# Macaron block on one core: the attention steps move out of a stage of their own and into the slots of the feed-forward pipeline

## The edit

The two feed-forward stages become one run of 8 batches, 64 heads and 256 slots (`SLOTS`). The attention has no list of steps of its own: from slot 50 (`FIRST_PAIR`) to 177 each slot carries two row-maximum steps, and 9 slots later (59 to 186, `LAG` 18 steps) the two turned steps, with the gathering products in every second slot. The last small attention product is in slot 191. `beside(t)` tells slots 50 to 191, and in these each engine walks a new order: PE puts the gathering, the four 32-row matmuls, both value halves, first outputs, query, transposes, score, context and second outputs in that order; ACT and DVE put the attention's work at the front or behind the values. Outside these slots the order is the old one.

Six PSUM banks (0 to 5) are shared by nearly all of it: `banks()` gives each use the bank taken longest ago, and `free()` waits for the release of whatever was in it. Bank 7 holds the first of each two maximum steps and some contexts, bank 6 what is gathered. The attention gets its own normalised input (`xm`, `xmn`, DVE statistics of its own), tiles no longer share memory with `pt`, three groups of key rows are kept instead of four (`KEPT`), and six exponentials instead of eight (`HELD`). SP issues the attention's rows between the weight loads. Every batch of the second feed-forward stage starts its preparation one slot after its attention result is added (slots 95 and 96 for the first). Totals of products, exponentials and reductions are unchanged.

```diff
+FIRST_PAIR = 50
+PAIR, LAG = 2, 18
+KEPT, HELD = 3, 6
-STEPS_BESIDE = {125: 2, 126: 2, 127: 4, 128: 3, 129: 3, 130: 3, 131: 4, 132: 3, 133: 3, 134: 3}
-SLOTS_BEHIND = (260, 266, 272, 278, 290, 294, 298, 302)
+STATISTICS, NORMALISE, TURN_INPUT, INPUT_REST, STACK, VALUES, CONSTANT = -11, -10, -9, -8, (-7, -5), -3, -2
...
+def ring(what, i, t):
+    if not beside(t):
+        if what in ("values0", "values1", "outputs0", "outputs1"):
+            return 0, 1, 2, 3
+        return {"context": (7,), "probabilities": (6,)}.get(what, (4, 5))
+    if what == "attention":
+        return ((7,), (0, 1, 2, 3, 4, 5))[i % PAIR]
+    return {"context": (0, 1, 2, 7), "gathered": (6,), "query": (0, 1)}.get(what, (0, 1, 2, 3, 4, 5))
...
+            def section(t):
+                s = first_step(t)
+                for i in range(s, s + PAIR):
+                    if 0 <= i < STEPS:
+                        attention(i)
+                    if 0 <= i - LAG < STEPS:
+                        turned(i - LAG)
```

PE's order inside `beside(t)`:

```diff
+                if beside(t):
+                    if t + V_AHEAD < TILES:
+                        values(t + V_AHEAD, 0)
+                    if context_at(t) is not None:
+                        gathered(context_at(t))
+                    section(t)
+                    if t + V_AHEAD < TILES:
+                        values(t + V_AHEAD, 1)
+                    if 0 <= t - O_BEHIND < TILES:
+                        outputs(t - O_BEHIND, 0)
+                    if running and k == 1 and g < HEADS - 1:
+                        query(g + 1)
...
+                    if 0 <= t - 1 < TILES:
+                        probabilities(t - 1)
+                    if running:
+                        score(t)
+                    for c in CONTEXT_BLOCKS[k] if 1 <= g <= HEADS else ():
+                        context(g - 1, c)
+                    if 0 <= t - O_BEHIND < TILES:
+                        outputs(t - O_BEHIND, 1)
```

DVE's:

```diff
+                if beside(t):
+                    if 0 <= s < STEPS:
+                        attention_max(s)
+                    if 0 <= s < STEPS:
+                        attention_max(s + 1)
+                    if t + V_AHEAD < TILES:
+                        values(t + V_AHEAD)
+                    if running:
+                        row_max(t)
+                    if 0 <= t - 1 < TILES:
+                        pt_rest(t - 1)
...
```

More of the change, by code:

```diff
@@ L68, in group_of @@
[L68 to L116, removed]
@@ new lines, in banks, with take @@
+def banks():
+    place, last = {}, {}
+    def take(use, at):
+        place[use] = (at, last.get(at), len(place))
+        last[at] = use
+    for use, at in ((("setup", 0), 6), (("products", 0), 2), (("products", 1), 3), (("transposes", 0), 4), (("logits", 0), 5)):
+        take(use, at)
+    for t in SLOTS:
+        for use in slot_uses(t):
+            near = [b for b in ring(*use, t) if not half_done(last.get(b), t)]
+            near = near or [b for b in range(6) if not half_done(last.get(b), t)]
+            take(use, min(near, key=lambda b: (place[last[b]][2] if b in last else -1, near.index(b))))
+    return place
@@ L164 @@
+PLACE = banks()
 class Chain:
@@ L1194, in _ @@
[L1194 to L1196 removed]
+                    if 0 <= t - O_BEHIND < TILES:
+                        outputs(t - O_BEHIND)
+                    if k == 2 and 1 <= g <= HEADS:
+                        context(g - 1)
+                    if running and (h, k) == (1, 0) and n < BATCHES - 1:
+                        prep(n + 1)
+                    attention_small(t)
@@ L1321, in _ @@
             dve.wait_ge(x_first, 16)
-            statistics(0)
-            normalise(0, 0)
+            for k in range(QT):
+                last = tile_statistics(0, k)
+            own.link(last)
+            v.memset(tick[:], 0.0)
+            aggregate()
+            normalise(0)
             commit_x(0)
@@ new lines, in outputs @@
+            def outputs(u):
+                j, k = u // QT, u % QT
+                dve.wait_ge(o1_mm, u + 1)
+                dve.wait_ge(o_act, u + 1)
+                if k == 0:
+                    dve.wait_ge(gn_ready, j + 1)
+                p = place("outputs1", u)
+                for e in range(G):
+                    o = ot[:, u % 2, e * D:(e + 1) * D]
+                    last = v.scalar_tensor_tensor(o, p[:, e * D:(e + 1) * D],
+                                                  gn[:, j % 2, k, G + e:G + e + 1], o, ALU.mult, ALU.add)
+                if j == HEADS - 1:
+                    own.link(last)
+                    a = ot[:, u % 2, :]
+                    last = v.tensor_tensor(a[:, 0:2 * D], a[:, 0:2 * D], a[:, 2 * D:4 * D], ALU.add)
+                last.then_inc(o_dve, 1)
@@ L1575, in _ @@
+                    if batch_at(t, PUT_OUTPUT) is not None:
+                        residual(batch_at(t, PUT_OUTPUT))
         @block.gpsimd
```

1843 lines of the change are left out of this document (881 added, 962 removed).

## What the kernel has to compute

```
x = x + 0.5 * ffn(layernorm(x))      # x is 4 batches x 512 rows x 128, fp32
x = x + attention(layernorm(x))      # 16 heads of 8
x = x + 0.5 * ffn(layernorm(x))      # the same ffn weights again

ffn: H = 8 heads, E = 8 experts, P = 128, top-2 gates gate_v, gate_o from sigmoid logits
  q = x q_w[h];  k = x k_w[h];  v = sum_e gate_v[h,e] * (x v_w[h,e])
  ctx = softmax(q k^T / sqrt(P)) v
  out = sum_h sum_e gate_o[h,e] * (ctx o_w[h,e])
attention: qkv = x W_qkv^T + b;  softmax(q k^T / sqrt(8)) v for 16 heads;  out @ W_out^T + b_out
```

## The kernel as it stood

| | |
|---|---|
| median of 3 runs | 1512.88 us (1512.54 to 1517.17) |
| the profiled execution | 1513.46 us, its span from first to last instruction 1511.7 us |
| busy share of the span | PE 97%, PEld 73%, DVE 84%, ACT 80%, POOL 66% |
| mean granted TensorE clock | 0.993 of 2.4 GHz |
| HBM traffic | 107 GB/s over the span |

### Its profile

One profiled execution on the slowest core, in us unless ns is written; L12 is line 12 of the kernel. 1 busy time (PEld: TensorE's weight loads), 2 busy tenths in 40 slices (PEclk: granted clock), 3 DMA queues, 4 the chain that ended last, 5 costly groups with the idle time before them and its releaser, 6 DMA issues. The chain is left out here.

```text
span 1511.7 us, 25864 instructions
## 1 busy us (share of the span) xinstructions
PE 1460.4 (97%) x7249; PEld 1101.3 (73%) x7249; DVE 1264.8 (84%) x3378; ACT 1204.6 (80%) x3603; POOL 993.5 (66%) x1758
## 2 busy tenths in 40 slices
PE   7899999999999999989998999999999999999997
PEld 5677888888888888853333358888888888888885
DVE  7999889888988877888889759988898889877775
ACT  4788888888888888848887878888788788888884
POOL 4688877777777777653351336776677767776664
PEclk9999999999999999999999999999999999999999
DMA  6344433332243336302221022333333333333321
GB/s 204 126 128 144 163 138 112 112 112 104 100 140 108 110 111 209 112 29 84 85 70 46 12 112 84 113 112 113 119 112 112 112 102 107 110 111 117 112 84 35
DMA packets 50837, 163.48 MB, mean 108 GB/s; under 512 B 3460, under 2 KB 26630, under 8 KB 34310
## 3 DMA queue, kind: packets, MB, share of 16 engines
q1 hardware_dynamic: 50694, 161.82, 30.8%
HBM read 136.64 MB, written 25.17 MB: 107 GB/s over the span
## 5 line engine op out<-in xcount | busy, mean ns | idle before, releaser
L1028 ACT ACTIVATE vt<-bank,gate 128x128 f32<-128x128 f32 x1024 | 293.2, 375 | 131.1 <-PE bank L541 121.9
L1395 DVE SCALAR_TENSOR_TENSOR ot<-bank,gn,ot 128x128 f32<-128x128 f32 x1024 | 287.7, 343 | 59.0 <-ACT ot L1067 37.0
L1677 POOL TENSOR_TENSOR vt<-vt 128x256 f32<-128x256 f32 x256 | 197.7, 772 | 200.4 <-DVE vt L1381 199.5
L1067 ACT ACTIVATE ot<-bank,gn 128x128 f32<-128x128 f32 x1024 | 292.4, 374 | 27.6 <-PE bank L541 20.5
L1381 DVE SCALAR_TENSOR_TENSOR vt<-bank,gate,vt 128x128 f32<-128x128 f32 x1024 | 285.8, 341 | 10.0 <-ACT vt L1028 9.9
L1703 POOL TENSOR_TENSOR ot<-ot 128x256 f32<-128x256 f32 x252 | 192.3, 763 | 79.3 <-DVE ot L1395 74.6
L1408 DVE TENSOR_TENSOR pt<-bank,pt 128x512 fp32r<-128x512 f32 x256 | 175.4, 685 | 72.2 <-ACT pt L1055 70.6
L1371 DVE TENSOR_REDUCE nmin<-bank 128x1 f32<-128x512 f32 x256 | 173.4, 677 | 64.0 <-PE bank L541 63.7
L539 PE MATMUL bank<-wv,xhl 128*128 128x512 f32 x512 | 224.0, 438 | 1.6 <-DVE vt L1381 1.6
L539 PE MATMUL bank<-wo,chl 128*128 128x512 f32 x512 | 205.7, 402 | 5.9 <-DVE chl L1364 3.8
L1044 ACT ACTIVATE pp<-bank,nmin 128x512 f32<-128x512 f32 x256 | 178.1, 696 | 41.1 <-DVE nmin L1371 39.8
(11 more groups left out here) (196 smaller groups left out, 2983.5 us busy)
## 6 DMA issues: line engine op xcount, KB each, us to landing
wv<-wv_split SPq DMA_DIRECT2D x56, 1024.0 KB, 4.8
wo<-wo_split SPq DMA_DIRECT2D x56, 1024.0 KB, 4.8
wv_split<-wv SPq DMA_DIRECT2D x8, 1024.0 KB, 5.0
wo_split<-wo SPq DMA_DIRECT2D x8, 1024.0 KB, 7.4
qk<-qk_rows SPq DMA_DIRECT2D x32, 256.0 KB, 2.9
qk_rows<-qs SPq DMA_DIRECT2D x24, 256.0 KB, 2.9
rawv<-in_L_ffn_v_w SPq DMA_DIRECT2D x8, 512.0 KB, 6.2
rawo<-in_L_ffn_o_w SPq DMA_DIRECT2D x8, 512.0 KB, 8.3
```

The lines of the kernel that those rows point to most:

```text
L1028: last = activation(vt[:, u % 2, e * P:(e + 1) * P], gb[0][:, e * P:(e + 1) * P], ACT.Copy, scale=gate[:, n % 2, k, h * E + e:h * E + e + 1])
L1067: last = activation(ot[:, u % 2, e * D:(e + 1) * D], output_bank(f, i, 0)[:, e * D:(e + 1) * D], ACT.Copy, scale=gn[:, j % 2, k, e:e + 1])
L1395: last = v.scalar_tensor_tensor(o, output_bank(f, i, 1)[:, e * D:(e + 1) * D], gn[:, j % 2, k, G + e:G + e + 1], o, ALU.mult, ALU.add)
L1677: own.link(g_.tensor_tensor(a[:, 0:2 * P], a[:, 0:2 * P], a[:, 2 * P:4 * P], ALU.add))
```

## On the chip

Faster: a run takes 1.1% less time than it did.

The changed kernel takes **1497.65 us** (median of 4 runs, 1497.47 to 1498.55). The kernel before took 1513.91 us beside it (4 runs, 1512.54 to 1517.17). The ratio is 0.989, with a 95% interval of 0.9857 to 0.9923: faster by 1.1%. The profiled execution is one of 1498.55 us with a span of 1496.8 us, where before it was 1513.46 and 1511.7.

What follows compares the result with a forecast made beforehand. PE bounds the feed-forward slots, a PE-DVE-ACT loop the attention. Removing its 225.7 us stage from 1513.5, adding 177.8 us of PE load and 28 of stalls gives 1493.6, hence 1493 us; forecast range 1478 to 1508, outer range 1468 to 1534.

Steps and rivals of the forecast that it cites:

- PE's load: Attention work added to PE in slots 50 to 186: 177.8 us together, 1.30 a slot.
- the loop of three engines: PE, DVE and ACT limiting the old attention stage, where PE waits 65.5 us in 105 pieces for the row maximum.
- The 28 us for stalls: Lag of DVE and ACT felt by PE: 20 us in 26 heads, 8 us for four batches' inputs, stacks, head values.
- the floor: PE's load alone in slots 50 to 186: at least 6.10 us a slot, time at least 1465.6 us.
- My sum: Whole kernel: 1513.5 - 225.7 + 177.8 + 28 = 1493.6 us profiled, 1493 us as the median.
- Before slot 50, "nothing": Slots ahead of 50 keep the old order, with four banks rotating: no cost.
- Behind slot 187, "nothing": Slots behind 191 keep the old order, four banks rotating: no cost, plain slots still 4.80 us.
- T: Length of one of the 137 lengthened slots, 50 to 186: forecast 6.30 us, against 4.80 for a plain slot.
- Rival 1: Slots 50 to 186: PE alone sets the pace, T under 6.19, under 1478 us, at best 1465.6; chance 0.16.
- Rival 2: Bank ring stalls PE in every head; 2.2 us a head gives 1541 us; above 1517, mostly this, chance 0.25.
- Rival 3: Four 32-row matmuls come apart into two groups: 0.44 us a slot, 60 us in all; 1508 to 1517, mostly this, 0.13.
- break-even per slot: Length of the 137 lengthened slots at which the change gains nothing: 6.45 us.

Runs made afterwards that it cites:

- B: Changed kernel with unused work added per slot, one engine at a time: a matmul on PE 1530.08 us, a row maximum on DVE 1539.1, an exponential on ACT 1505.96.
- D: Changed kernel with a separate buffer for the first batch's second stacked product and queries free to use any of six banks: 1487.47 us, ratio 0.9841.
- C: Changed kernel with all attention left out: 1376.06 us; the same with queries also free to use any of the six shared banks: 1292.84 us.
- E: D with feed-forward normalisation on POOL instead of DVE: from the second batch on 1490.22 us, only for the four batches prepared in slots 50 to 191 1484.71.
- A: Changed kernel with the first batch's second stacked product in its own memory in `pm`: 1493.3 us, ratio 0.9859.
- F: Changed kernel with bank 5 taken out of the shared ring in slots 50 to 191: 1572.89 us, ratio 1.0406.
- G: D with PE's two attention steps put on either side of the second half of the values: 1576.38 us.

## Review

### Why the prediction was right, and where it was not

**PE's load was right.** Sizes came from start-to-start gaps in single timelines, and they held where nothing waits: 1.61 against 1.62 us for a gathering slot, 0.63 to 0.64 against 0.65 for the group of four, and one more matmul at 32.4 / 137 = 0.24 (B). That PE and not the loop of three engines sets the pace is shown by B: what is added on PE is paid whole.

**The 28 us for stalls were right in sum, less so in their parts.** Measured against the floor, the stretch lost 858.5 - 137 x 6.10 = 22.8 us, or 25.4 if the 2.3 us of the first batch's small products, which lie before slot 50, are taken out of the floor and nothing is rounded (858.5 - 657.6 - 175.5). I had given them to DVE's preparation and ACT's copies alike. B shows that ACT has room, so its `mt`, `oT` and `oR` copies are not to be charged as I did. The 25.4 us are 5.9 of the query's two-bank rule (D), 7.5 that the slots cost over 4.80 without any attention (C), of which the kernel before had 3.4 already, and 12.1 of waits that come with the attention. My sum had the first two at nothing. Cut another way, some 10 us stand in the 73 sections without a gathering (0.79 instead of 0.65 us), 3 us hang on the normalisation (E), and the rest of these waits was not taken apart. PE's stalls do name `o_dve` and `s_exp`, as I said: between slots 50 and 187 weight loads wait 35 times for `ot` on DVE, 12.8 us, though mostly on k = 2 and not on k = 0 and 3, and 22 times for the softmax, 5.5 us, on k = 0. But the longest single waits, up to 1.1 us, were in front of the query and named `m_max`, a use that I never followed through the ring, because I read its exception as a detail.

**Before slot 50, "nothing": wrong.** This is the term of the sum that failed. I had looked at the order of the plain slots, which did stay, and at the waits of SP, for which I wrote that three slots cover them. But the one `qs`/`qf` buffer is waited for by ACT, in its own queue, with two slots between the stacks, and no slot covers ACT: 5.48 us in one wait, for which A won back 4.35 us of time. Another 3.8 us come in slot 49 with the softmax's new place in a slot; C shows 2.9 of them without any attention, and 2.0 returned behind 187. Some 2.3 us (one input, one set of head values, two stacks) were in my sum already, though as part of slots 50 to 186. The 2.5 us up to slot 8 I can't explain; part of them differs from run to run (slot 32 comes at 190.2 us here, at 189.1 and 188.7 in the runs of A and D, at 187.8 before).

**Behind slot 187, "nothing": right in the number** for the slots (323.6 against 323.5), but by two amounts that cancel: the 2.0 us that the scores' return gives (C), and 2.1 us that the changed kernel takes more than that run. The 2.4 us at the very end come from the last head's outputs, whose four banks now rotate: in the kernel before PE waits there four times for `ot`, 1.3 us in all, the first and the last of them

```profile
1487.99 0.50 PE L539 MATMUL bank<-wo,chl 128*128 128x512 f32 x1 [0.34 <-ACT ot L1067]
...
1502.44 0.50 PE L539 MATMUL bank<-wo,chl 128*128 128x512 f32 x1 [0.46 <-DVE ot L1400]
```

where in the changed kernel one wait of 0.17 us is left. That accounts for about half; the rest was not followed.

**The sum.** I forecast -20.2 us and the profiled executions differ by 14.9. The stretch from 50 to 187 came out 8 us better than my sum (4.6 us by T, and 3.4 because before it took 661.0 us of slots where I subtracted 657.6), the end 2.4 better, and the stretch before slot 50 15.5 worse. 1493 against 1497.65 is thus two misses of opposite sign, not one small one: that the number came so close is in part luck, while T, the term on which I hung the sign, came out at 6.27 against 6.30.

**The rivals.** Rival 1 (PE alone, under 1478 us) fell, but not by far: with three edits the stretch is 849.5 us, 6.20 a slot. Rival 2 was false with six banks and true with five (F). Rival 3 happened in few slots: in five of 60 sections the last matmul came 0.40 us or more behind the first, in four of these, one a batch, with the wait for `pt_dve` that I had named. Its price was real: I had 0.44 us a slot for it and G measured 0.64, since each further group pays its two edges too. My estimate of 0.50 us for four such matmuls with their edges, made from the ratio in the Trainium skill (TensorE: Matmul & The Clock Gate, Packing small matmuls), was too low: four in distinct row groups cost 0.63 to 0.65 and two cost 0.62. I had divided a full matmul's 0.23 us by that ratio, which compares the four with the same four run one by one; no run here has them one by one, so the ratio itself is neither borne out nor refuted. What counts here is the number of groups, not of matmuls in them.

### What to carry to other kernels

When work is put beside other work, add up the load of the engine that will set the pace, in start-to-start gaps, and compare it with the break-even per slot before anything else; here that gave 6.10 against 6.45 and settled the sign. Then look for what the change made scarcer to fit everything in (a buffer halved, a ring's exception for one use), and ask of each who waits for it **in order**, and what stands behind that wait: these cost 4.4 and 5.9 us here, while the loads were off by 0.02 us a section at most. Before trusting a kernel with a part left out as a base, see that the rings still fall the way they did: the same one-line rule cost 6 us in the whole kernel and 83 us without the attention. And subtract it only from a kernel with the same rule: 187.6 us for the attention, where the changed kernel with its rule would have given 193.4.

### What the runs showed of the hardware that I had not expected

- Two 32-row matmuls in distinct row groups take as long on PE as four, 0.62 (G) against 0.63 to 0.64 us (the six undisturbed sections of the changed kernel), from the full matmul ahead to the second one behind, less two of 0.23.
- When PE had started no matmul from 265.32 to 267.59 us, behind ACT's pause of 5.5 us, the granted clock fell: it was 0.50 from 268 to 271 us, the lower of its two levels (1.2 and 2.4 GHz), and back at 1.00 at 272. Without the pause (A) it stayed at 1.00 through the same slots. The lower level cost about 1.6 us here, not much less than the wait itself with 2.0.
- Bringing ACT from 81% to 87% busy cost PE a seventh of the added work, and adding to DVE at 86% cost it about half. Two engines with nearly one busy share can be far apart in what they hold up.
